# Two reorderings in a graph network kernel: dense stage (GpSimd, VectorE) and attention stage (looped form, whole-group normalise, y products last)

### What is the reference?

```python
h = relu(layernorm(x))
# attention; src, dst with self-loops appended
hw = (h @ W).reshape(n, 4, 64)
e = leaky_relu((hw * a_src).sum(-1)[src] + (hw * a_dst).sum(-1)[dst], 0.2)
ee = exp(e - segment_max(e, dst)[dst])
alpha = ee / (segment_sum(ee, dst)[dst] + 1e-16)
y = segment_sum(hw[src] * alpha, dst) + bias_gat + h @ W_res + b_res
x = x + gamma * (y - mean(y)) * rsqrt(var(y) + 1e-5) + beta
h = relu(layernorm(x))
# twice: z = segment_sum((z @ W)[src] * norm, dst) + b, from z = h
x = x + prelu(z, prelu_a)
```

### What does the change do?

In the dense stage GpSimd's turn becomes: tags, scaled products (`zs`), beta adds, the three powers; before it was beta adds, `zs`, tags, powers. VectorE does the second norm's shift (`nb1`) first in its turn, ahead of the two gamma products.

In the attention stage VectorE and GpSimd run in the loop of four turns. GpSimd copies the indices of a group to a small tile one turn ahead, issues the eight gathers of a group in a row instead of with the two powers between them, and does the first norm's power ahead of them and the second's behind (one group earlier than before). VectorE divides and adds y for all four tiles at once, after the last sum, instead of in two halves, and does the shifts ahead of the denominator and the gamma product and skip add at the end of its turn. ScalarE does the turn copies ahead of the exponential and the messages. TensorE forms the message products ahead of the y products, and these wait for the whole y of the group before instead of for its halves.

```diff
                 def step(i, b):
+                    if runs(i, 4, G):
+                        g, c = i - 4, (b - 4) % U
+                        dve.wait_ge(r1_ready, g + 1)
+                        after(dve, n1_ready, g - 1)
+                        nc.vector.scalar_tensor_tensor(nb1[c % 2][:], mv1[c % 2][:, :, 0], -1.0, r1[c % 2][:],
+                                                       ALU.mult, ALU.mult).then_inc(nb1_ready, 1)
                     if runs(i, 3, G):
...
-                    if runs(i, 4, G):
-                        g, c = i - 4, (b - 4) % U
-                        dve.wait_ge(r1_ready, g + 1)
-                        after(dve, n1_ready, g - 1)
-                        nc.vector.scalar_tensor_tensor(nb1[c % 2][:], mv1[c % 2][:, :, 0], -1.0, r1[c % 2][:],
-                                                       ALU.mult, ALU.mult).then_inc(nb1_ready, 1)
...
+                    tag_step(i)
+                    if runs(i, 5, G):
+                        g, c = i - 5, (b - 5) % U
+                        for m in range(K):
+                            pool.wait_ge(zp_ready, K * g + m + 1)
+                            after(pool, zt_ready, K * (g - 1) + m + 1)
+                            passed(pool)
+                            nc.gpsimd.tensor_scalar(zs[:, m, :, :], zp[c % 2][:, m, :, :], am_col[:, m:m + 1],
+                                                    abz_col[:, m:m + 1], ALU.mult, ALU.add).then_inc(zs_ready, 1)
...
-                    if runs(i, 5, G):
-                        g, c = i - 5, (b - 5) % U
-                        for m in range(K):
-                            pool.wait_ge(zp_ready, K * g + m + 1)
-                            after(pool, zt_ready, K * (g - 1) + m + 1)
-                            passed(pool)
-                            nc.gpsimd.tensor_scalar(zs[:, m, :, :], zp[c % 2][:, m, :, :], am_col[:, m:m + 1],
-                                                    abz_col[:, m:m + 1], ALU.mult, ALU.add).then_inc(zs_ready, 1)
-                    tag_step(i)
...
-                    def edge_index(c, n):
-
-                        return flat(index)[:, 4 * c + n:4 * c + n + 1]
-
-                    def gather_source(i, q, c):
-                        nc.gpsimd.indirect_dma_start(
-                            hs[q][:, c, :], None, halves,
-                            bass.IndirectOffsetOnAxis(edge_index(Q * i + c, 0), 0)).then_inc(hs_got[q], 16)
-
-                    def gather_node(i, b, c):
+                    def copy_stage(s, q):
+                        nc.gpsimd.tensor_copy(stage[q][:], span(flat(index), s * 4 * Q, 4 * Q)).then_inc(staged, 1)
+
+                    copy_stage(0, 0)
+
+                    def gather(q, b, c, fix_one):
+                        if not fix_one:
+                            nc.gpsimd.indirect_dma_start(
+                                hs[q][:, c, :], None, halves,
+                                bass.IndirectOffsetOnAxis(stage[q][:, 4 * c:4 * c + 1], 0)).then_inc(hs_got[q], 16)
                         nc.gpsimd.indirect_dma_start(
                             nd[b][:, c, :, :].rearrange("p n d -> p (n d)"), None, nodes,
-                            bass.IndirectOffsetOnAxis(edge_index(Q * i + c, 1), 0)).then_inc(nd_got[b], 16)
+                            bass.IndirectOffsetOnAxis(stage[q][:, 4 * c + 1:4 * c + 2], 0)).then_inc(nd_got[b], 16)
 
                     def step(i, b):
-                        q = b % 2
+                        if runs(i, 3, S + 1):
+                            g, q = i - 3, (b - 3) % 2
+                            pool.wait_ge(vy_ready, g + 1)
+                            after(pool, yn_ready, g - 1)
+                            nc.gpsimd.tensor_tensor(ry[q][:], vy[q][:], neg_half[:, 0:Q], ALU.pow).then_inc(ry_ready, 1)
                         if runs(i, 0, S + 1):
+                            q = b % 2
+                            fix_one = isinstance(i, int) and i == S
+                            pool.wait_ge(staged, i + 1)
                             after(pool, x1_ready, i - U + 1)
                             after(pool, diff_ready, i - 1)
-                            gather_node(i, b, 0)
-                        if runs(i, 0, S):
-                            gather_source(i, q, 0)
-                        if runs(i, 5, S + 1):
-                            g, r = i - 5, (b - 5) % 2
+                            passed(pool)
+                            for c in range(1 if fix_one else Q):
+                                gather(q, b, c, fix_one)
+                        if not isinstance(i, int) or i < S:
+                            if not isinstance(i, int) or i >= 1:
+                                pool.wait_ge(hs_got[(b - 1) % 2], 64 * (b_count(i, b, 1, 2) + 1))
+                                pool.wait_ge(nd_got[(b - 1) % U], 64 * (b_count(i, b, 1) + 1))
+                                passed(pool)
+                            copy_stage(i + 1, (b + 1) % 2)
+                        if isinstance(i, int) and i == S + 2:
+                            pool.wait_ge(fix_zero, 1)
+                            for q in range(2):
+                                pool.wait_ge(acc_sent[q], 16 * ((S + 1 - q) // 2))
+                            nc.gpsimd.indirect_dma_start(fix[:], None, partial, bass.IndirectOffsetOnAxis(end_index[:, 0:1], 0),
+                                                         bounds_check=EP - 1, oob_is_err=False).then_inc(fix_got, 16)
+                        if runs(i, 4, S + 1):
+                            g, q = i - 4, (b - 4) % 2
                             pool.wait_ge(vx_ready, g + 1)
                             after(pool, nbx_ready, g - 1)
-                            nc.gpsimd.tensor_tensor(rx[r][:], vx[r][:], neg_half[:, 0:Q], ALU.pow).then_inc(rx_ready, 1)
-                        if runs(i, 0, S):
-                            gather_node(i, b, 1)
-                            gather_source(i, q, 1)
-                            gather_node(i, b, 2)
-                        if runs(i, 3, S + 1):
-                            g, r = i - 3, (b - 3) % 2
-                            pool.wait_ge(vy_ready, g + 1)
-                            after(pool, yn_ready, g - 1)
-                            nc.gpsimd.tensor_tensor(ry[r][:], vy[r][:], neg_half[:, 0:Q], ALU.pow).then_inc(ry_ready, 1)
-                        if runs(i, 0, S):
-                            gather_source(i, q, 2)
-                            gather_node(i, b, 3)
-                            gather_source(i, q, 3)
-                        if isinstance(i, int) and i == S + 2:
-                            pool.wait_ge(fix_zero, 1)
-                            for r in range(2):
-                                pool.wait_ge(acc_sent[r], 16 * ((S + 1 - r) // 2))
-                            nc.gpsimd.indirect_dma_start(fix[:], None, partial, bass.IndirectOffsetOnAxis(end_index[:, 0:1], 0),
-                                                         bounds_check=EP - 1, oob_is_err=False).then_inc(fix_got, 16)
-
-                    stages(pool, S, LAGE, step, first=(S + LAGE) // U)
+                            nc.gpsimd.tensor_tensor(rx[q][:], vx[q][:], neg_half[:, 0:Q], ALU.pow).then_inc(rx_ready, 1)
+
+                    stages(pool, S, LAGE, step)
...
-                    def normalise(g, q, n):
-                        cols = slice(2 * n, 2 * n + 2)
-                        dve.wait_ge(acc_ready, Q * g + 2 * n + 2)
-                        if n == 0:
-                            dve.wait_ge(rden_ready, g + 1)
-                            after(dve, y_ready, 2 * g)
-                            after(dve, yn_ready, g - 1)
-                        nc.vector.tensor_tensor(
-                            an[:, cols, :].rearrange("p q (h c) -> p q h c", h=H),
-                            acc[q][:, cols, 0:D].rearrange("p q (h c) -> p q h c", h=H),
-                            rden[:, :, cols].rearrange("p h q -> p q h").unsqueeze(3).broadcast_to([P, 2, H, HC]),
-                            ALU.mult).then_inc(an_ready, 1)
-                        dve.wait_ge(an_ready, 2 * g + n + 1)
-                        nc.vector.tensor_tensor(ye[q][:, cols, :], ps_y[:, cols, 0:D], an[:, cols, :], ALU.add).then_inc(y_ready, 1)
...
-                        if runs(i, 2, S):
-                            g, q = i - 2, (b - 2) % 2
-                            denominator(g, q)
-                            after(dve, acc_ready, Q * g)
-                            nc.vector.tensor_tensor(by_head(head[:]), by_head(acc[1 - q][:, Q - 1, 0:D]),
-                                                    wt[q][:, 1, :, 0].unsqueeze(2).broadcast_to([P, H, HC]), ALU.mult
-                                                    ).then_inc(head_ready, 1)
-                            if not isinstance(g, int) or g >= 2:
-                                dve.wait_ge(acc_sent[q], 16 * b_count(i, b, 2, 2))
...
+                        if runs(i, 2, S):
```

(113 more changed lines are left out.)

### Where does the old version spend its time?

How to read it: one execution, slowest core, us unless ns; L and a number is a source line. 1 busy time by engine, 2 the same in 40 slices (tenths; PEclk the granted TensorE clock), 3 DMA queues, 4 the chain that set the end, 5 groups by cost and what they waited for, 6 DMA issues and landing times. The chain is left out here.

```text
span 3986.8 us, 65819 instructions
## 1 busy us (share of the span) xinstructions
PE 3126.0 (78%) x14210; PEld 2277.9 (57%) x14210; DVE 3309.3 (83%) x9459; ACT 2422.5 (61%) x6300; POOL 3043.0 (76%) x3463
## 2 busy tenths in 40 slices
PE   3999999999999999999995888888888300177777
PEld 2666666666666666666663766676666300144444
DVE  5999999999999999999996677777777655577776
ACT  2888888888888888888884445544445433211111
POOL 4999998999999999899994555555555377677777
PEclk9999999999999999999997867777777655587887
DMA  3767766677766767666673555445554388777775
GB/s 116 251 244 253 248 248 246 243 254 247 251 250 248 253 245 254 239 249 251 245 254 130 158 164 165 160 160 169 167 167 162 134 281 292 242 254 243 249 242 191
DMA packets 243906, 878.81 MB, mean 220 GB/s; under 512 B 51561, under 2 KB 55499, under 8 KB 218712
## 3 DMA queue, kind: packets, MB, share of 16 engines
q1 hardware_dynamic: 177592, 726.01, 51.2%
q0 software_dynamic: 66208, 151.80, 12.4%
HBM read 312.76 MB, written 568.62 MB: 221 GB/s over the span
## 5 line engine op out<-in xcount | busy, mean ns | idle before, releaser
L805 PE MATMUL ps_y<-w_ya,h0t 128*128 128x256 f32 x3136 | 715.8, 382 | 3.1 <-DVE ps_y L567 3.1
L781 PE MATMUL ps_z<-h1t,w 128*128 128x512 f32 x1568 | 705.4, 592 | 0.0
L805 PEld LDWEIGHTS ps_y<-w_ya,h0t 128*128 128x128 f32 x3136 | 584.6, 191 | 76.5 <-DVE ps_y L567 3.3
L710 ACT ACTIVATE n<-x,nb,r 128x256 f32<-128x256 f32 x784 | 406.6, 589 | 280.2 <-DVE nb L549 280.2
L658 POOL TENSOR_TENSOR nd<-xg,beta_b 128x512 f32<-128x512 f32 x392 | 490.6, 1273 | 46.5 <-DMA xg<-in_x 46.5
L1064 POOL DMA_INDIRECT ndg<-nodes,index x197 | 196.0, 995 | 372.2 <-DVE x1e L1285 279.8
L781 PEld LDWEIGHTS ps_z<-h1t,w 128*128 128x128 f32 x1568 | 282.6, 190 | 281.2 <-issue 281.2
L731 ACT ACTIVATE nd<-xg,nb,r 128x256 f32<-128x256 f32 x784 | 405.4, 592 | 36.5 <-DVE nb L572 36.5
L632 POOL TENSOR_TENSOR r<-ve,neg_half 128x4 f32<-128x4 f32 x392 | 402.4, 1027 | 30.7
L561 DVE SCALAR_TENSOR_TENSOR x<-ps_y,ry,nd 128x256 f32<-128x256 f32 x784 | 340.4, 476 | 23.1 <-POOL ry L632 23.1
L760 PEld LDWEIGHTS ps_td<-ident,n 128*128 128x128 f32 x1568 | 169.3, 141 | 315.9 <-issue 301.5
(11 more groups left out here) (298 smaller groups left out, 7587.2 us busy)
## 6 DMA issues: line engine op xcount, KB each, us to landing
nodes<-nd SPq DMA_DIRECT2D x196, 1024.0 KB, 4.0
xg<-in_x SPq DMA_DIRECT2D x196, 512.0 KB, 6.3
rows<-n SPq DMA_DIRECT2D x196, 512.0 KB, 4.8
out_x<-og SPq DMA_DIRECT2D x196, 512.0 KB, 6.5
partial<-acc SPq DMA_DIRECT2D x49, 544.0 KB
x_slots<-x1e SPq DMA_DIRECT2D x49, 512.0 KB
rows<-n1e SPq DMA_DIRECT2D x49, 512.0 KB, 5.5
h1own<-rows SPq DMA_DIRECT2D x49, 512.0 KB, 5.7
```

Of the source, the lines that this page charges most:

```text
L710: last = nc.scalar.activation(n1[c][:, t, 0:D], x1[c][:, t, :], ACT.Relu, bias=nb1[c % 2][:, t:t + 1], scale=r1[c % 2][:, t:t + 1])
L781: last = nc.tensor.matmul(ps_z[m][:], w_12[:, k, m * P:(m + 1) * P], h1t[c % 2][:, k, :, :].rearrange("p t n -> p (t n)"), start=k == 0, s ...
L805: last = nc.tensor.matmul(o, h0t[c % 2][:, h * HT + t, k, :], w_sum[:, k, :], start=False, stop=t == HT - 1 and k == K - 1, skip_group_che ...
```

### How long did it take before?

| | before |
|---|---|
| time, median of 3 | 3991.32 us (3990.14 to 4001.37) |
| profiled execution: own time, span | 3988.49 us, 3986.8 us |
| busy share of the span: PE, DVE, ACT, POOL | 78%, 83%, 61%, 76% |
| dense, 200 to 2100 us: busy PE, DVE, POOL; granted clock | 1752.75, 1860.25, 1732.26 of 1900 us; 1.00 |
| attention, 2200 to 3050 us: busy PE, DVE, POOL; granted clock | 726.02, 626.25, 479.56 of 850 us; 0.74 |
| two turn copies of ScalarE (`ht<-ps_te`), at 2509.99 us | 1.13 us |
| gaps between the indirect DMA issues of GpSimd | 0.2 to 0.3 us |

### What did the forecast say?

The prediction took GpSimd to bound the changed dense stage and the softmax ring the attention stage: 3991 us, less 45 for the dense stage, plus 115 for the attention stage, about 4060 us, range 3955 to 4160.

### Faster or slower?

New time over old: 0.9745, so faster.

The changed kernel takes 3893.34 us (3889.14 to 3901.06, 4 runs) against 3996.35 us (3990.14 to 4001.64) for the kernel before, measured together: a ratio of 0.9745, 95% interval 0.972 to 0.977, so it is 2.5% faster. The forecast was 4060 us, slower, and missed.

A forecast was written before the change was run, and what follows sets the result against it.

The forecast's parts named there:

- The dense stage: Dense stage, 196 turns: with the beta adds moved, GpSimd becomes the limit; 0.2 to 0.3 us a turn back, about 45 us.
- The wait for the power: Attention stage: VectorE's wait for the first norm's power on GpSimd, 6.8 us in 100, goes away.
- The step that failed: Attention stage: messages, division and y add, and turn copies lengthen the ring by 5.1 us a turn.
- softmax ring: Attention stage, 49 turns of about 18.4 us: taken as the bound; net 2 to 3 us a turn longer, about 115 us.
- waits that go: Attention stage: message product's delay (1.39 us in some turns) and VectorE's wait for the power leave, about 2.1 us a turn.
- The added terms: Attention ring: two more messages 1.7 us, two more tiles of division and y add 1.4, turn copies about 2.
- The turn copies: Attention stage, ScalarE: copies ahead of the exponential add about 2 us over what the softmax hides.
- granted clock: Attention stage, TensorE: a clock lower than 0.74 would stretch the y products, all in the ring; no size given.
- The other side: Attention stage: the power's wait sets most turns, so its removal pays for the longer ring; near 3945 us, faster 0.24.

### Why was the prediction wrong?

**The main cause of the 2.5% is two changes of order on GpSimd.** The kernel before with only the dense stage changed and GpSimd's powers put ahead of the gathers in the attention stage took 3900.52 us, a ratio of 0.9758 (0.9742 to 0.9774); the full change has 0.9745 (0.972 to 0.977). Alone, the dense stage gave 0.990 (3959.61 us) and the powers 0.9868 (3948.03 us). With the first norm's power put back behind four gathers, the changed kernel took 4003.05 us, 110 us more.

**The dense stage: right, and sized well.** The forecast was that a 4-column shift of VectorE, held to 1.02 us by GpSimd's beta adds, would fall to 0.15, that GpSimd would then be the limit, and that 0.2 to 0.3 us a turn, 45 us in all, would come back. The shift's mean fell from 1.10 to 0.15 us, GpSimd's turn from 10.54 to 10.36 us in the stretch read, and the attention stage began 36 us earlier (2154.0 instead of 2190.4 us). GpSimd's waits for VectorE's statistics fell from 32.2 to 0.3 us in 1800. The Trainium skill ("GPSIMD Engine Reference", section Specifications) says that GpSimd shares its SBUF interfaces with VectorE and contends with VectorE instructions that have two SBUF inputs; the shift reads two SBUF tensors, and the trace agrees. Only a small part of the 0.9 us that VectorE lost showed up in the time, because GpSimd had only 0.18 us of slack in the turn read (0.19 on average over 171 turns).

**The wait for the power: right in kind and about right in size.** The forecast took out VectorE's wait for the first norm's power, 6.8 us in 100, about 1.3 us a turn. Over 700 us and 36 turns it was 42.4 us, 1.2 us a turn or some 58 us for 49 turns. Moving the powers alone gave 49 us by the medians, 53 by the ratio.

**The step that failed: 5.1 us added to the softmax ring of each turn, and nothing taken off for TensorE's new order.** The softmax ring is softmax, exponential, messages, sums, y added, y products, next softmax: each step waits for the one before, so its length bounds the turn from below. The forecast was that two more messages, two more tiles of division and add, and the turn copies ahead of the exponential would lengthen it by 5.1 us, less 2.1 for waits that go, so 115 us in all. The stage lost 51 us instead. One turn of the kernel before, and then one of the kernel after, show the two parts of the ring:

```profile
2519.81 0.19 DVE L1158 TENSOR_SCALAR low<-ps_ye 128x32 f32<-128x32 f32 x1
...
2528.83 0.69 DVE L1214 TENSOR_TENSOR ye<-ps_ye,an 128x512 f32<-128x512 f32 x1
...
2529.58 0.40 PE L1414 MATMUL ps_ye<-bias_ya,ones 3*128 3x264 bf16 x1 [2.62 <-DVE ye L1214]
...
2541.82 0.19 DVE L1158 TENSOR_SCALAR low<-ps_ye 128x32 f32<-128x32 f32 x1 [3.57 <-PE ps_ye L1420]
```

```profile
2509.75 0.18 DVE L1159 TENSOR_SCALAR low<-ps_ye 128x32 f32<-128x32 f32 x1
...
2511.74 0.24 ACT L1354 ACTIVATE wt<-arg 128x40 f32<-128x40 f32 x1 [0.31 <-DVE arg L1183]
...
2517.65 1.19 DVE L1267 TENSOR_TENSOR ye<-ps_ye,an 128x1024 f32<-128x1024 f32 x1
...
2527.14 0.18 DVE L1159 TENSOR_SCALAR low<-ps_ye 128x32 f32<-128x32 f32 x1
```

Means over the turns of 2200 to 3000 us, in us (softmax starts at `low`; the add is the one that lets TensorE go on, the first half before and the whole after):

| | before | before, powers first | after |
|---|---|---|---|
| turns | 41 | 43 | 44 |
| start of the softmax to the end of the add of y | 7.75 | 6.43 | 9.05 |
| end of the add to the next softmax | 11.42 | 11.72 | 8.98 |
| within it, all y and logit products of a group | 10.01 | 9.42 | 6.64 |

- *The added terms were 2.6 us, not 5.1* (9.05 against 6.43, with the powers moved in both). The turn copies, priced at 2 us, cost almost nothing: the exponential began 0.20 us behind the softmax's last operation after, and 0.07 before.
- *TensorE's new order, which had no term, took 2.7 us off the other part* (8.98 against 11.72). Before, the y products that stood behind TensorE's wait for y ran at a granted clock of 0.50 (2529.6 to 2541.5 us) and took 2.13 us a tile; after, they ran at 1.00 (2519.2 to 2525.7 us) and took 1.16. The median y product fell from 647 to 386 ns.

The two cancel. The forecast named the granted clock only as something that could get worse, though TensorE's order was part of the change.

**Which products run slow is a matter of order.** In these rows the granted clock is low behind TensorE's longer waits, 2.62 us before and 3.26 after. After, the message products come first behind that wait and take 5.16 us for sixteen, against 3.70 at a granted clock of 1.00 (2.4 GHz), but there they have slack: they overlap with sums, division and add. The Trainium skill ("TensorE: Matmul & The Clock Gate", section What's actually happening) describes a gate that lets through half the pulses when the array has been idle and all when it has been busy; the trace agrees with the two levels, 0.50 and 1.00 in the stretches just named.

TensorE's order and the rest of the attention stage's change hang together:

- With the y products alone put ahead again, the changed kernel took 4350.58 us, with a turn of 26.8 us instead of 17.9. All its y products ran at the low clock, 3.03 us a tile instead of 1.64 with bias and logit products, and from the add of y to the next softmax it took 12.38 us instead of 8.98. The message products then stood ahead of the transposes, and ScalarE's copies of these ahead of the exponential, which began 6.21 us behind the softmax instead of 0.20.
- With the message products alone put ahead in the kernel before, the y products ran at 386 ns and the time still was 4006.55 us, a ratio of 1.0022, because the y products then waited for the message products: they began 6.05 us behind the add instead of 0.91.

**What binds now.** A ring through GpSimd: the power, eight gathers in a row, their landing, VectorE's differences and variance, and the next power. VectorE waits for the gathers' landing (22.1 us in 100) and GpSimd for VectorE's variance (25.0 us in 100). The y products end 1.4 us before VectorE comes for them (2525.78 against 2527.14; 1.64 on average over 44 turns), so the added terms of the softmax ring cost nothing further. That holds only with the power ahead: with it behind four gathers the changed kernel's attention stage took 961.6 us, 53 us more than the 908.5 us of the kernel before.

**The chances.** Faster had 0.24 and the range ended at 3955 us, 62 us above the time. The other side was worded as the power's wait paying for the longer ring, 3945 us. It was TensorE's order and clock that paid for the ring, and the power's 49 to 53 us came on top.

**Open.** Why two turns of every four after take 18.5 us and two 17.5 was not tried; in most of the long ones one gather issue took 1.67 us instead of 0.95. Nor was it split which of the loop, the whole-group add and ScalarE's order costs how much by itself.

### What carries over to other kernels?

An in-order engine that issues transfers delays every small result that stands behind them: put the 1 us operation that another engine needs ahead of the run of issues, and price the move by that engine's own wait, which here gave 58 us for 49 to 53 measured. Where TensorE has to wait once in every turn, as here for some 3 us, give the place right behind the wait to products with slack, since here they were the ones at the low clock, and check that they do not stand in front of something else in the ring. A reordering of several engines is to be costed as one ring, each term at the clock that it will have in its new place and less what already overlaps there: here 5.1 us were forecast, 2.6 came, and TensorE's order took off 2.7.

### What did the runs show of the hardware?

GpSimd and VectorE hold each other up both ways. The first norm's power on GpSimd, 4 columns, took 1.04 us in the kernel before and 1.86 to 2.07 us after (median 1.97, 2200 to 3000 us), where VectorE's 1.23 us skip add, with two SBUF tensors, starts at the same moment; moved behind four gathers it took 1.045 us again. Here GpSimd was the one held, in the ring that now binds. Timeline of the kernel after:

```profile
2508.61 1.23 DVE L1310 TENSOR_TENSOR x1e<-xge,ndg 128x1024 f32<-128x1024 f32 x1
2508.64 2.06 POOL L1074 TENSOR_TENSOR rye<-vy,neg_half 128x4 f32<-128x4 f32 x1 [4.10 <-DVE vy L1303]
```

That is about 1 us in each of 49 turns. Whether the kernel gets it back with the power clear of the skip add was not tried.
